# First attention's entry: the latent projection of the second half of the tokens behind step 1 in place of in front of it

### Which function is being tuned?

```python
def _L0_attn_ref(x, w_q, w_k, w_v, w_o, w_lq, w_lk, w_lv, w_lo):
    q = x @ w_q                       # 32 heads
    k, v = x @ w_k, x @ w_v           # 8 heads
    lq = x @ w_lq                     # 512 -> 128
    lk, lv = lq @ w_lk, x @ w_lv      # 32 heads
    q, k, lk = rope(q), rope(k), rope(lk)
    attn = causal_attn(q, repeat(k, 4), repeat(v, 4))
    lat = causal_attn(q, lk, lv)
    return attn @ w_o + lat @ w_lo

x = x + 0.5 * ffn0(layernorm(x))
x = x + attn0(layernorm(x))           # the change is in the entry of this block
x = x + 0.5 * ffn0(layernorm(x))
x = x + 0.5 * ffn1(layernorm(x))
x = x + attn1(layernorm(x))
x = x + 0.5 * ffn1(layernorm(x))
```

### Which lines change?

The entry ran step 0, then `other_half` on each engine, then step 1. `other_half` had on TensorE the wait for the last normalised tile and the latent projection of tokens 512 to 1023, and on ScalarE and VectorE the high and low parts of layernorm tiles 6 and 7 and then those of the projection. Now only the parts of tiles 6 and 7 stay between the steps (`first_done`); the projection with its wait and its two parts stands behind step 1 (`second_done`). TensorE's wait for the low part of the projection, which stood behind step 1, is taken at the first output product of step 2, which overwrites the bank.

```diff
-        def a0_run(eng, step, other_half, second_done=lambda: None):
+        def a0_run(eng, step, first_done, second_done):
             step(Step(0, 0))
-            other_half()
+            first_done()
             step(Step(0, 1))
             second_done()
             for g in range(KVH - 1):
...
-            a0_run(pe, lambda st: a0_tensor_step(pe, st, lambda: turn_tiles((6, 7))), other_half,
-                   lambda: pe.wait_ge(a_lq_lo, 2))
+            a0_run(pe, lambda st: a0_tensor_step(pe, st, lambda: turn_tiles((6, 7))), lambda: None,
+                   other_half)
...
                 if first:
                     pe.wait_ge(a_added, done.added)
+                if first and done.number() == 0:
+                    pe.wait_ge(a_lq_lo, 2)
                 pe.wait_ge(a_o_lo, n + 2)
...
-            def other_half():
-                tiles_hi((6, 7))
-                latent_hi(1)
-
...
-            a0_run(act, lambda st: a0_scalar_step(act, st), other_half)
+            a0_run(act, lambda st: a0_scalar_step(act, st), lambda: tiles_hi((6, 7)), lambda: latent_hi(1))
...
-            def other_half():
-                tiles_lo((6, 7))
-                latent_lo(1)
-
...
-            a0_run(dve, lambda st: a0_vector_step(dve, st, tiles_between), other_half)
+            a0_run(dve, lambda st: a0_vector_step(dve, st, tiles_between), lambda: tiles_lo((6, 7)),
+                   lambda: latent_lo(1))
...
-            a0_run(pool, lambda st: a0_gpsimd_step(pool, st), lambda: None)
+            a0_run(pool, lambda st: a0_gpsimd_step(pool, st), lambda: None, lambda: None)
```

### What does the profiler show before the change?

One profiled execution on the slowest core, in us unless ns is written; L12 is line 12 of the kernel. 1 busy time (PEld: TensorE's weight loads), 2 busy tenths in 40 slices (PEclk: granted clock), 3 DMA queues, 4 the chain that ended last, 5 costly groups with the idle time before them and its releaser, 6 DMA issues.

```text
span 1805.0 us, 32176 instructions
## 1 busy us (share of the span) xinstructions
PE 1739.7 (96%) x11116; PEld 1518.6 (84%) x11116; DVE 1098.4 (61%) x3305; ACT 1084.0 (60%) x3077; POOL 928.9 (51%) x1170
## 2 busy tenths in 40 slices
PE   7989999999999999999999999999999998899798
PEld 6779989989999998999999899989888776677567
DVE  6665465456456555644654664565565677888756
ACT  3355565566566656755665665576563264888964
POOL 4555544555554555554455555455542255777850
PEclk9999999999999999999999999999999999999999
DMA  4300021012001101200110120011012111000101
GB/s 145 108 22 13 7 71 36 1 36 71 7 17 61 36 1 42 65 7 19 59 36 1 48 65 1 18 60 36 1 54 64 42 52 55 1 2 2 37 12 47
DMA packets 35424, 65.79 MB, mean 36 GB/s; under 512 B 4032, under 2 KB 4672, under 8 KB 35264
## 3 DMA queue, kind: packets, MB, share of 16 engines
q1 hardware_dynamic: 35264, 63.73, 11.5%
HBM read 61.62 MB, written 2.10 MB: 35 GB/s over the span
## 4 chain that ended last, share of the span: by engine, by line
PE 74%; DVE 8%; ACT 8%; issue 6%; POOL 3%; DMA 0%; SPq 0%; DVEq 0%; POOLq 0%; ACTq 0%
PE bank L363 57%; PE bank L1105 6%; PE bank L1092 4%; PE bank L1107 3%; ACT s L1219 2%; PE bank L1677 2%; PE bank L1648 1%; ACT s L1743 1%; DVE h L761 1%; PE bank L1664 1%; DVE work L1324 1%; DVE work L772 1%; POOL h L839 1%; DVE x L1393 1%; ACT h L684 1%
## 5 line engine op out<-in xcount | busy, mean ns | idle before, releaser
L363 PE MATMUL bank<-W,oT 128*128 128x512 f32 x1632 | 432.1, 400 | 0.8 <-DVE x L1880 0.8
L1430 POOL TENSOR_TENSOR qk<-work,qk 128x512 fp32r<-128x512 f32 (+1 forms) x160 | 192.9, 1206 | 431.9 <-ACT qk L1210 431.8
L363 PEld LDWEIGHTS bank<-W,oT 128*128 128x128 f32 x1632 | 288.3, 189 | 48.5 <-DVE x L1880 1.2
L1226 ACT COPY pt<-bank 128x384 f32<-128x384 f32 x256 | 122.0, 476 | 324.1 <-PE bank L1092 323.8
L1422 POOL TENSOR_TENSOR work<-work,table 128x512 f32<-128x512 f32 (+1 forms) x160 | 191.3, 1195 | 134.3 <-ACT work L1205 134.3
L1219 ACT ACTIVATE s<-s,neg_max 128x128 f32<-128x128 f32 (+1 forms) x512 | 227.6, 445 | 49.8 <-DVE neg_max L1338 48.3
L363 PE MATMUL bank<-W,xnA 128*128 128x320 f32 (+1 forms) x1056 | 190.1, 334 | 2.3 <-DVE xnA L348 1.7
L1315 DVE TENSOR_TENSOR work<-bank,table 128x512 f32<-128x512 f32 (+1 forms) x160 | 102.0, 638 | 129.4 <-ACT work L1205 129.4
L363 PEld LDWEIGHTS bank<-W,xnA 128*128 128x128 f32 x1056 | 165.6, 188 | 14.7 <-DVE xnA L348 2.6
L363 PE MATMUL bank<-qk 128*128 128x256 f32 (+1 forms) x768 | 166.0, 351 | 0.9 <-POOL qk L1430 0.9
L1358 DVE COPY lvv<-bank 128x320 f32<-128x320 f32 x128 | 62.9, 491 | 170.1 <-PE bank L363 170.0
(11 more groups left out here) (111 smaller groups left out, 3495.9 us busy)
## 6 DMA issues: line engine op xcount, KB each, us to landing
raw<-in_weights SPq DMA_DIRECT2D x215, 256.0 KB, 2.7
x<-in_x SPq DMA_DIRECT2D x8, 256.0 KB, 5.2
out<-x SPq DMA_DIRECT2D x8, 256.0 KB, 2.1
row<-in_bias_rows SPq DMA_DIRECT2D x5, 256.0 KB, 2.8
table<-in_constants SPq DMA_DIRECT2D x4, 240.0 KB, 3.0
b_qk<-in_bias_rows SPq DMA_DIRECT2D x1, 512.0 KB, 3.7
b_val<-in_bias_rows SPq DMA_DIRECT2D x1, 256.0 KB, 3.1
table<-in_constants SPq DMA_DIRECT2D x1, 66.0 KB, 2.6
```

The costliest lines, as they stand in the source:

```text
L363: last = nc.tensor.matmul(out_ap, lhs(i), rhs(j), start=start and k == 0, stop=stop and k == 2)
L1226: nc.scalar.copy(pt0[:, k, :], bank[PT][:, 0:3 * P]).then_inc(a_pt, 1)
L1430: nc.gpsimd.tensor_tensor(lo, work[:, 2 + s, st.columns(what)], hi.bitcast(F32), ALU.subtract).then_inc(a_rope_lo, 1)
```

### How long did it take before?

| what | value |
|---|---|
| median of three runs | 1806.8 us |
| the three runs | 1804.63, 1806.80, 1810.41 us |
| the profiled execution's own time | 1806.92 us |
| its span | 1805.0 us |
| PE (TensorE matmul) busy | 1739.7 us, 96% |
| PEld (TensorE weight load) busy | 1518.6 us, 84% |
| DVE (VectorE) busy | 1098.4 us, 61% |
| ACT (ScalarE) busy | 1084.0 us, 60% |
| POOL (GpSimd) busy | 928.9 us, 51% |
| chain that ended last | PE 74%; DVE 8%; ACT 8%; issue 6%; POOL 3% |

### What happened to the run time?

The kernel needs nearly the same time, 0.17% less.

The changed kernel takes 1802.6 us (median of 22 runs, 1800.08 to 1804.92), against 1805.2 us for the kernel before, timed beside it (22 runs, 1803.03 to 1810.41). The medians are 2.6 us apart. The ratio is 0.9983, with a 95% interval of 0.9977 to 0.9989, which makes the difference about 3 us (2 to 4). It is within 0.3%, but it is a difference.

A forecast was written before the change was run, and what follows sets the result against it. It took TensorE's own work and its waits for one layernorm tile to set the pace; no work is removed. Step 2 starting 0.6 to 2.3 us earlier, taken as 1.3 off 1806.8, gave 1805.5 us, range 1801.5 to 1809.5.

The forecast's parts named there:

- TensorE's wait of 1.78 us for the last tile: Between steps 0 and 1: step 1's transposes and scores need nothing of the split tiles, so they fill this wait.
- the chain from the rotation to the second weighting: VectorE in step 1: takes 4.0 us; started at 114.5, releases the weighting at about 118.5 to 119; TensorE idles 1 to 1.6.
- the weighting's end: End of step 1: near 119.9 us, then the latent product to near 122.8 (at 2.88 us) or 124.5 (at 4.60).
- the low clock on the product: Latent product after the wait: 4.60 us at granted clock 0.64, against 2.88 for the first half's; both lengths were carried forward.
- Step 2's turn: TensorE, at 125.11 us in the kernel before: starts 0.6 to 2.3 us earlier, taken as 1.3.
- the cast and the split, now behind step 1: ScalarE's and VectorE's latent split behind step 1's own work: 2 us or more to spare before output(0) writes that bank.
- a shift is carried on to the end: Behind the entry: TensorE is busy 100.00 of 100 us from 140 on, so the shift lasts, apart from small later waits.
- The case that it named for a slower kernel: Low clock on more products of steps 1 and 2, plus weight-split waits in every group: some 1813 us; slower had chance 0.04.

The follow-up runs named there:

- the change once more: The changed kernel, unaltered, timed again beside the kernel before: 1803.96 us (11 runs) against 1805.01 us (21 runs), ratio 0.9992.

### Why the prediction's range held, and which of its steps did not

The timings make the changed kernel about 3 us faster, and the traces show 1.66 us of that as the work of the new order, in the entry. The entry interval is the time from VectorE's copy of step 0's last value tile to TensorE's turn of step 2. In the first two profiles it fell by 3.25 us, from 12.33 to 9.08. Of this 1.6 us is clock: the kernel before, unaltered, ran the latent product in 4.60 us in one execution, with a granted clock of 0.50 from 115.8 to 118.3 us, and in 3.01 us at full clock in the next, where its interval was 10.74 us. The other 1.66 us is the order.

The main cause of these 1.66 us: in the kernel before, step 1's softmax waited for the whole latent projection, on two paths at once. TensorE's product (3.0 us) stood ahead of step 1's scores, and ScalarE's cast (0.59 us) and VectorE's split (0.69 us) of its result stood ahead of step 1's rotation and minima. The change takes all of it out of both paths, and lets the product run where nothing but TensorE's own order waits for it. The chain of waits of the kernel before, in its execution at full clock (start, length, what):

```profile
112.52 1.21 DVE xnB L348 x2
...
113.77 3.02 PE bank L363 x12
...
116.82 0.59 ACT lqT L1177
...
117.44 0.04 DVE lqT L1270
117.47 0.57 issue
118.05 0.69 DVE work L1324
```

Tile split, product, cast, split, rotation: one after the other. With the change the tile split hands straight over to the rotation:

```profile
112.98 0.99 DVE xnB L348 x2
113.97 0.21 issue
114.17 0.69 DVE work L1319
```

From the last value copy to the rotation is 6.02 us before (112.03 to 118.05) and 1.60 after (112.57 to 114.17), 4.42 less. From the rotation to the second weighting is 3.99 us in both. From there to step 2's turn is 0.73 us before and 3.49 after, 2.76 more, because the product now stands there. 4.42 - 2.76 = 1.66 us, the whole difference between 10.74 and 9.08 us. Of it, 1.23 us are the cast and the split with their issue (116.82 to 118.05), and most of the rest is that the product takes 3.02 us of the chain behind a wait, and 2.76 in the running stream of the changed kernel.

Both paths had to be cleared. With the product put back ahead of step 1 and only its cast and split left behind it, the interval was 10.44 us: VectorE was ready and stood 4.02 us until the scores came. With product, cast and split behind step 1, but TensorE made to wait for the tiles ahead of step 1 as before, it was 10.44 us too, with VectorE standing 1.25 us.

ScalarE and VectorE take their work in program order, which is why the place of the cast and the split in their queues counts. "TensorE: Matmul & The Clock Gate" of the Trainium skill, section "Architectural detail: the array is 16× 32×32, not 1× 128×128", calls the queues of these two strict FIFO (first in, first out). The runs agree: with the product moved behind the scores alone, the copy of the turned block started at 117.28 us, right behind the cast of the projection, though the block was there at 112.3.

Point by point, the prediction's steps:

- It said that step 1's transposes and scores fill TensorE's wait of 1.78 us for the last tile. They do: the idle time is gone in the changed kernel. What it did not say is that this counts only together with the rest. With the wait filled by 15 transposes whose result is not used, and the order as before, the interval was 10.75 us, against 10.74 with the wait. With step 1's scores moved into the wait and the cast and the split left in place, it was again 10.75 us. With the whole projection behind step 1, the same wait costs 1.36 us (10.44 with it, 9.08 without).
- It said that the chain from the rotation to the second weighting takes 4.0 us, starts at about 114.5, and leaves TensorE 1 to 1.6 us idle. It took 3.99 us, started at 114.17, and left 1.49 us. That VectorE's chain sets the weighting is the mechanism that the traces show. The idle time came out in its range partly by luck: both of its ends were put late, the weighting at 118.5 to 119 (it started at 118.16, on a time axis 0.2 us ahead of the other) and the end of TensorE's work ahead of it at about 117.5 (it came at 116.67).
- It put the weighting's end near 119.9 and added the full length of the product, 2.88 or 4.60 us. By these terms the order alone, at the same low clock before and after, is worth 0.6 us (125.11 less 124.5); at full clock it measured 1.66. This is the sum that was mis-sized. The weighting ended at 119.05, which is 119.25 on the time axis of the kernel before, so that term was 0.65 us too long. The other 0.4 us is overlap of rows: the product started at 118.81, ahead of the weighting's modelled end, and the next turn at 121.65, ahead of the product's.
- It took the low clock on the product for a trait of the kernel before, which might or might not follow the move, and mixed the cases to 1.3 us. But with the same 1.78 us of idle the same kernel ran the product in 3.01 us in another execution. Step 2's turn, expected 0.6 to 2.3 us earlier, came 3.25 us earlier against the execution at low clock, from which it was forecast, and 1.66 us earlier against the one at full clock. That 1.66 lies near the middle of the range is in part chance, as the range was made from a case of low clock both before and after and one of low clock before alone.
- It said that the cast and the split, now behind step 1, end 2 us or more ahead of the first output product, which writes their bank. They do: the split started at 122.47 and took 0.69 us, and that product started at 127.24.
- It said that a shift is carried on to the end, since TensorE is busy for 100 of 100 us behind the entry. Late in the attention the traces still have it. From the last value copy to one and the same weighting the time was 1180.90 us in the kernel before at full clock, and 1178.64 and 1179.93 in the two executions of the change: 2.26 and 0.97 us less, about 1.6 in the mean. Behind it other differences cover the shift in a single execution. The first execution of the change has a span of 1802.9 us and the one of before at full clock 1802.8, in spite of the shorter entry: from that weighting to the end it was 511.7 us and 509.9. From 1500 to 1710 us their granted clocks were 0.96 and 0.97, and 0.01 of 210 us is, as a rough estimate, 2 us.
- The case that it named for a slower kernel, waits of the shifted weight splits in every group, did not happen: from 125 to 1290 us TensorE idles for 5.3 and 4.8 us in the two executions of before (1165 less 1159.73 and 1160.21 busy), and for 3.6 and 4.9 us in those of the change.

The weighting late in the attention, in the kernel before at full clock, in the change, and in the change once more:

```profile
1292.93 0.67 PE L1105 MATMUL bank<-pt,lvv 128*128 128x256 f32 x2 [0.43 <-DVE oT L1351]
...
1291.21 0.67 PE L1105 MATMUL bank<-pt,lvv 128*128 128x256 f32 x2 [0.45 <-DVE oT L1346]
...
1291.76 0.67 PE L1105 MATMUL bank<-pt,lvv 128*128 128x256 f32 x2 [0.45 <-DVE oT L1346]
```

TensorE's busy time from 1500 to 1710 us in the first two of these, and from 125 to 1290 us in the first profile of the change (stretch, its length, busy time, matmuls, granted clock, DMA share, GB/s):

```profile
1500.00:1710.00 210.00, 189.67 (x1707) 0.97 0.06 17
...
1500.00:1710.00 210.00, 189.28 (x1697) 0.96 0.05 16
...
125.00:1290.00 1165.00, 1161.38 (x7406) 1.00 0.11 32
```

The time itself was forecast at 1805.5 us, 1.3 less than the 1806.8 of before, and measured 1802.6. Of the 2.9 us between them, 1.6 is the start, as the kernel before took 1805.2 us in 22 runs and not the 1806.8 of three; the rest is the gain, 2.6 us by the medians where 1.3 was forecast. The range of 4 us to each side is three times the forecast change, so that the time fell into it says little of the mechanism.

What stays open is the size of the gain in the whole time. The first timing, with its interval from 2 to 4 us, shows a gain but lies above 1.66 us. The second, 0.9992 (0.9983 to 1.0001), fits 1.66 us, which is a ratio of 0.9991, and also fits no gain at all. A low clock on the product in some executions of the kernel before would add 1.6 us in each of these. The small idle times up to 1290 us differ by over 1 us between executions of one kernel, and so does what the clock costs behind it. None of these shares was measured over the timed runs.

### What carries over to other kernels?

An idle time of the busiest engine is not by itself a gain to be had: follow the chain through it, and ask what comes later if the idle time is filled. Here filling it alone was worth nothing, and with the projection's product, cast and split out of the way as well it was worth 1.36 us; these three stood, by program order, in front of a softmax that did not need them. Move a side product together with all its followers on every engine; half a move gave 0 to 0.3 of 1.66 us. And look at the granted clock of the stretch before a term is taken from its rows: one profile can hold a low clock that other executions of the same kernel do not have.

### What did the runs show of the hardware?

The low clock moved between executions. The kernel before had it on the latent product in one, which took 4.60 us, and not in the next, with the product at 3.01 us, with TensorE idle for 1.78 us ahead of it in both. Two more kernels with that idle time in the same place, the one with TensorE's wait kept ahead of step 1 and the one with only the cast and the split moved, did not have it either (1.00 from 112 to 125 us). The granted clock was 0.50 from 115.8 to 118.3 us in the first, which is the 1.2 GHz level, and 1.00, the 2.4 GHz one, over the product in the second (the columns of this row: stretch, length, busy time of PE, PEld, DVE, ACT and POOL, clock, DMA share, GB/s):

```profile
113.80:116.80 3.00, 3.00 (x14) 2.47 (x15) 0.00 (x0) 0.00 (x0) 0.00 (x0) 1.00 0.00 0
```

The same idle time thus went with either level: the low one in one of four profiled executions. "TensorE: Matmul & The Clock Gate" of the Trainium skill, section "What's actually happening", gives these two levels, and says that the number of matmuls at the low one at a kernel's start differs between runs of the same kernel. The traces agree on the levels, and show that such a difference also occurs in the middle of a kernel, where it was worth 1.6 us.
